# The first loads of the attention weights issued from ACT's queue, and the key weights split first

### What does this kernel compute?

```
x = x + attention(layernorm(x), ctx_768, Wq, Wk, Wv, Wout, bout)   # q = xn @ Wq, k = ctx @ Wk, v = ctx @ Wv, 8 heads
x = x + ffn(layernorm(x), Wr, rb, W1, W2, W3, Ws1, Ws2, Ws3)       # 8 routed experts, 2 per token, and a shared one
```

### What was edited?

The nine loads of the attention weights move from SP's instruction stream into ACT's, ahead of all else that ACT does. SP issues the loads that are left in their old order. ACT's hi parts of the two pieces of Wk move ahead of its copy of unit c0, those of Wv and Wq stay ahead of k0. DVE's lo parts of Wk move ahead of the statistics of x and of c0 and c1.

```diff
@@ block.sync
             load_ctx(0, 0)
             sp.dma_start(x_in[:], x_rows(0, 2)).then_inc(x_loaded, 16)
-            load_weight(Wk, 0, "k", True)
-            load_weight(Wv, 2, "v", True)
-            load_weight(Wq, 4, "q", False)
-            sp.dma_start(stage[:, 3072:4096].rearrange("p (k n) -> p k n", k=4),
-                         Wout.rearrange("(k p) n -> p k n", p=128)).then_inc(aw_in["o"], 16)
             sp.dma_start(bout_sb[:], bout.rearrange("(o d) -> o d", o=1).to_broadcast([N, D])).then_inc(bout_in, 16)
             load_ctx(1, 1)
@@ block.scalar
+            def load_weight(w, n, kind, split_rows):
+                act.dma_start(stage[:, n * 512:(n + 1) * 512], w[0:128, :]).then_inc(aw_in[kind], 16)
+                if split_rows:
+                    act.dma_start(stage[0:64, (n + 1) * 512:(n + 2) * 512], w[128:192, :]).then_inc(aw_in[kind], 16)
+                    act.dma_start(stage[64:128, (n + 1) * 512:(n + 2) * 512], w[128:192, :]).then_inc(aw_in[kind], 16)
+                else:
+                    act.dma_start(stage[:, (n + 1) * 512:(n + 2) * 512], w[128:256, :]).then_inc(aw_in[kind], 16)
+
+            load_weight(Wk, 0, "k", True)
+            load_weight(Wv, 2, "v", True)
+            load_weight(Wq, 4, "q", False)
+            act.dma_start(stage[:, 3072:4096].rearrange("p (k n) -> p k n", k=4),
+                          Wout.rearrange("(k p) n -> p k n", p=128)).then_inc(aw_in["o"], 16)
@@
             for n, name in enumerate(PROLOGUE):
-                for i in {"k0": range(6), "k1": (6, 7)}.get(name, ()):
+                for i in {"c0": (0, 1), "k0": (2, 3, 4, 5), "k1": (6, 7)}.get(name, ()):
                     split_hi(i)
@@ block.vector
             dve.memset(x1[1][:], 0.0).then_inc(x1_stored[1], 16)
+            for i in (0, 1):
+                split_lo(dve, i)
             statistics(1)
             for n, name in enumerate(PROLOGUE):
                 if name == "k0":
                     normed(1)
-                    for i in (0, 1, 4, 5):
+                    for i in (4, 5):
                         split_lo(dve, i)
```

### Where does the old version spend its time?

How to read it: one execution, slowest core, us unless ns; L and a number is a source line. 1 busy time by engine, 2 the same in 40 slices (tenths; PEclk the granted TensorE clock), 3 DMA queues, 4 the chain that set the end, 5 groups by cost and what they waited for, 6 DMA issues and landing times. The chain is left out here.

```text
span 1217.9 us, 27587 instructions
## 1 busy us (share of the span) xinstructions
PE 1142.2 (94%) x7710; PEld 1000.0 (82%) x7710; DVE 748.7 (61%) x2149; ACT 670.3 (55%) x1743; POOL 761.4 (63%) x805
## 2 busy tenths in 40 slices
PE   5889999999999999999999878999999999999993
PEld 4778888888888888888888666898888888888883
DVE  4667777787777778777777755776643333333331
ACT  4667767776776677677767544343233433343331
POOL 4779878977987897798789744666213333333332
PEclk9999999999999999999999979999999999999997
DMA  5203232132323213232321428422356336334855
GB/s 134 85 26 110 66 113 84 57 122 79 106 65 113 84 63 116 81 106 64 113 84 50 137 91 287 164 89 92 118 158 167 55 55 162 59 56 70 278 126 138
DMA packets 103761, 128.61 MB, mean 106 GB/s; under 512 B 18816, under 2 KB 71888, under 8 KB 103632
## 3 DMA queue, kind: packets, MB, share of 16 engines
q1 hardware_dynamic: 82864, 102.93, 26.2%
q0 software_dynamic: 11760, 16.06, 7.5%
q10 hardware_dynamic: 9072, 8.78, 2.5%
HBM read 77.81 MB, written 53.61 MB: 108 GB/s over the span
## 5 line engine op out<-in xcount | busy, mean ns | idle before, releaser
L513 POOL TENSOR_TENSOR probs<-probs,inv_sum 112x375 f32<-112x375 f32 x256 | 208.4, 815 | 92.2 <-DVE inv_sum L742 92.2
L600 ACT ACTIVATE probs<-bank,neg_max 112x375 f32<-112x375 f32 x256 | 147.0, 574 | 126.1 <-DVE neg_max L730 123.0
L1459 DVE TENSOR_TENSOR hT_lo<-bank,hT_hi 128x512 fp32r<-128x512 f32 x91 | 62.9, 692 | 219.3 <-ACT hT_hi L1229 219.3
L1192 POOL DMA_INDIRECT z_scratch<-stage,to_row x48 | 74.9, 1561 | 183.5 <-ACT stage L1237 134.4
L730 DVE TENSOR_REDUCE neg_max<-bank 112x1 f32<-112x375 f32 x256 | 127.7, 540 | 32.9 <-PE bank L878 32.4
L757 DVE TENSOR_TENSOR pT_lo<-bank,pT_hi 125x336 fp32r<-125x336 f32 x256 | 129.5, 506 | 27.2 <-ACT pT_hi L615 20.9
L907 PE MATMUL bank<-ident,probs 112*125 112x112 f32 x768 | 138.1, 289 | 8.2 <-POOL probs L513 8.2
L907 PEld LDWEIGHTS bank<-ident,probs 112*125 112x125 f32 x768 | 106.4, 190 | 42.9 <-issue 25.0
L1223 ACT ACTIVATE stage<-bank 128x512 f32<-128x512 f32 x91 | 54.4, 598 | 147.2 <-PE bank L1528 147.2
L479 POOL TENSOR_TENSOR v_lo<-v_raw,v_hi 125x512 fp32r<-125x512 f32 x96 | 123.4, 1285 | 7.5
L615 ACT ACTIVATE pT_hi<-bank 125x336 fp32r<-125x336 f32 x256 | 113.3, 443 | 13.3 <-PE bank L907 13.3
(11 more groups left out here) (267 smaller groups left out, 3320.2 us busy)
## 6 DMA issues: line engine op xcount, KB each, us to landing
w_split_scratch<-stage SPq DMA_DIRECT2D x16, 1536.0 KB, 6.2
ring<-w_split_scratch SPq DMA_DIRECT2D x16, 1536.0 KB, 11.8
stage<-in_L_ffn_W SPq DMA_DIRECT2D x48, 256.0 KB, 3.1
ctx_in<-in_ctx SPq DMA_DIRECT2D x32, 281.2 KB
xg<-x_sorted_scratch ACTq DMA_DIRECT2D x63, 136.0 KB, 2.2
x_in<-in_x SPq DMA_DIRECT2D x16, 224.0 KB, 4.1
x_res<-in_x SPq DMA_DIRECT2D x32, 112.0 KB, 3.0
x_scratch<-x SPq DMA_DIRECT2D x32, 112.0 KB, 1.9
```

Source lines behind the costliest of these rows:

```text
L513: pool.tensor_tensor(probs[:, s % 4, :], probs[:, s % 4, :], inv_sum[:, s:s + 1].to_broadcast([N, M]), ALU.mult).then_inc(probs_ready, 1)
L600: act.activation(probs[:, s % 4, :], S_BANK[s % 2][0:N, 0:M], ACT.Exp, bias=neg_max[:, s:s + 1], accum_out=row_sum[:, s:s + 1]).then_inc(e ...
```

### What were the times without the change?

| | |
|---|---|
| measured time, median of 3 | 1222.63 us (1221.67 to 1222.65) |
| the profiled execution's own time | 1219.67 us |
| its span in the profile | 1217.9 us |
| PE busy | 1142.2 us (94%) |
| DVE, ACT, POOL busy | 748.7, 670.3, 761.4 us |
| PE busy in the first 13.40 us | 1.49 us |
| granted TensorE clock over the span | 0.981 |

### What was expected?

The prologue's late Wk load was taken to bound the start of k0, with PE 94% busy after it. Gains of 1.0 to 2.3 us, plus up to 0.46 us, made likeliest about 2.1 us: 1220.5 us, range 1218.7 to 1222.6 us.

### Faster or slower?

Change in run time: +0.21%.

Over 39 executions of each kernel the change takes 1224.36 us (median, 1221.06 to 1228.70) and the kernel before 1222.44 us (1216.60 to 1224.40). The ratio is 1.0021, with a 95% interval of 1.0014 to 1.0028: the change makes the kernel slower, by 2.6 us (0.0021 x 1222.44), with an interval of 1.7 to 3.4 us.

A forecast was written before the change was run, and what follows sets the result against it.

The forecast's parts named there:

- Wk, issued at 0.8 us, would be there with the context or before it: Prologue: Wk arrives before or about with the context; its splits of 1.15 and 1.29 us fall largely into waiting time.
- The gain is at most 2.3 us: Start of k0: moves from 13.44 us to at best 11.13 us, when DVE finished the context; carried almost whole to the end.
- 0.46 us before k3: PE's wait before k3, because DVE finished k0 late; earlier weights take most of it away, up to 0.46 us.
- If wk_lo comes late: DVE in the prologue: wk_lo ending after 9.01 us shifts statistics and context by up to 1.29 us; gain about 1.0 us.
- The way to the other side: Shared DMA engines: context or x 3 us or more later, k0 at 14.5 us or later, about 1223.7 us; slower 0.05.

The follow-up runs named there:

- the second pair: Second profiles of the kernel before and of the whole change, both unaltered, one execution each on one chip: 1221.67 us and 1223.17 us.

### Why was the prediction wrong?

The forecast was 1220.5 us, a gain of about 2.1 us; the kernel became 2.6 us slower (ratio 1.0021, 1.0014 to 1.0028). The main cause is that the weights, issued on ACT's queue from 0.81 us on, take the DMA engines while the first context is on its way on SP's queue, and x behind it. The context, on which PE waits, lands at 13.47 and 11.54 us in two profiles, instead of 8.05 and 8.22 us; x, on which DVE waits ahead of its part of the context, lands at 14.96 and 13.28 us instead of 9.01 and 9.36 us. k0, the first product of keys, starts at 17.23 and 15.55 us instead of 13.44 and 13.69 us, 2.8 us later in the mean of the two pairs. Little behind makes it good: from the addition of the bias to the residual near 100 us to the end the kernel takes 1116.6 and 1116.8 us before and 1116.4 and 1115.7 us after (span less that time).

1. *Wk, issued at 0.8 us, would be there with the context or before it, and the context would not be later for it.* This is the step that failed: the forecast put the price of the shared DMA engines at nothing. With the issue 2.97 us earlier ACT could start on Wk only 0.56 us earlier (10.83 against 11.39 us), because the DMA engines were already the limit: from 5 to 13.5 us their share in the kernel before was 1.05 to 1.06 at 245 to 278 GB/s, and both kernels had moved 2.57 MB by 13.5 us. (Wk did come ahead of the context, but only because the context came so late.) And the context came 5.4 us later (3.3 us in the second pair). That this is the cause of the loss is shown by the whole change with the context's first loads cut so that they run on more of the engines: beside the same weights the context landed at 7.22 us, and the loss was gone (0.9994, 0.9979 to 1.0009, clear of the change's interval). What the late context and the late x cost each isn't separated: x came early with the context there, and DVE went on to it at 9.20 us without a wait. A run with only Wk on ACT's queue (512 KB in place of 2 MB beside the context) fits: the context landed at 10.44 us and k0 started at 13.71 us. Its time is not told from that of the kernel before (1.0005, 0.9991 to 1.0019), nor by itself from that of the change.

2. *Why the context suffers more than the weights.* It is a load over 125 partitions. Where such a load was in flight almost alone, in the kernel before from 16 to 17 us, the share of the DMA engines was 0.35, at 113 GB/s; from 5 to 13.5 us it was 1.05 and more. The Trainium skill, "DMA: Bandwidth & Descriptors", in the section "Why a DMA increments its semaphore by 16 and not by 1", says that a load is spread over the largest number of engines up to 16 that divides the outermost dimension of both its sides; for 125 that is worked out, as an estimate from this page, as 5 of 16, a share of 0.31, with which the trace's 0.35 agrees. The same page, under "Queues, rings and completion order", has each engine take turns between the queues that have work for it. The trace agrees: in the change from 13.5 to 17 us, with the rest of the weights on one queue and x and the second context on the other, each moved about the same, 0.22 and 0.20 MB, at a share of 0.34 together. So the last weights are late too (Wout, issued at 5.40 us, landed 12.2 us later), but Wk, at the head of its queue, was there at 10.83 us, ahead of the context. With loads over 112 and 13 partitions in place of 125, beside the same weights, the share from 3 to 5 us rose from 0.71 to 1.12 and the context came 6.25 us earlier than in the first profile of the change. That the spreading makes the difference is shown; that the crowd is on exactly five engines is inferred, since the trace has no row for a single engine.

3. *The gain is at most 2.3 us, up to where the finished context releases k0, and is carried to the end, plus up to 0.46 us before k3, the fourth product of keys.* Its carrying over failed too, even where the context was early. In the run with the context spread k0 started at 11.46 us, 1.98 us earlier than before, and yet POOL came to the residual at 30.44 us against 30.56 us. What bound the stretch behind k0 was the rest of the weights: ACT, in the order of its program, waited 1.01 us for Wq before the hi part of k0 and 1.13 us for Wout before that of k1, and v0, the first product of values, started at 18.77 us against 18.97 us. This is read from one profile; the times (0.9979 to 1.0009) don't exclude the forecast gain. The 0.46 us before k3 was itself a matter of the execution: in the second profile of the kernel before, where PE ran k0 to k3 more slowly, k3 waited for nothing. The forecast took the start of k0 for the gate and didn't follow ACT and DVE through the splits behind it, though ACT's row for Wk, with its wait of 1.34 us for a load, already said that the bytes were the limit.

4. *If wk_lo comes late, statistics and context shift by up to 1.29 us on DVE.* The mechanism is real, but didn't act in the change. With the old queue and the new order alone it cost 1.8 us (1.0015, 1.0001 to 1.0029), k0 at 15.62 us. In the whole change wk_lo, the lo part of Wk, ended at 12.77 us and DVE then waited 2.18 us for x (0.44 us in the second profile). There the new order helps: with the queue changed and the old order kept the kernel was 9.6 us slower than before (1.0079, 1.0053 to 1.0105), k0 at 22.11 us, since DVE had then to normalize x and split Wk behind the late context.

5. *The way to the other side: context or x lands 3 us or more later, about 1223.7 us.* This is what happened, by that mechanism, and slower by over 0.2% was given a chance of 0.05. Its size was put too low: k0 at 14.5 us or later and about 1.1 us lost (1223.7 against 1222.63 us), where k0 was at 17.23 and 15.55 us and 2.6 us were lost. What spoke for it was in the profile before: the stretch from 5 to 13.5 us had a DMA share of 1.05 and more, so any load that is brought forward there pushes another back.

6. *The size.* The first two profiles stand 5.4 us apart in span, twice the measured loss, the second two 1.5 us. The difference between the pairs is first that the context landed 1.9 us earlier in the second profile of the change than in the first. The rest is PE's pace: the kernel before ran 6.8 us at 1.2 GHz between 24 and 110 us in its first profile and 10.2 us in its second (which cost 1.2 us, 70.71 against 71.94 us between the same two additions to the residual), the change 10.2 and 13.6 us. How the landing is distributed over many executions stays open; two profiles give 3.3 and 5.4 us later than before.

### What carries over to other kernels?

In this case a second issuing queue saved issue time, not transfer time: where the DMA share is already near 1 it only decides whose bytes come first. So put on it what may come early without harm, and hold the rest behind the load that everything waits for. Before moving a load forward, ask what is in flight beside it, and on how many engines; here the load over 125 partitions, which kept about a third of the engines busy, was the one that lost, and cutting it into 112 and 13 mended that. And follow each engine's program past the first wait that is removed: the next in-order wait for a load may stand right behind it.

### What did the runs show of the hardware?

Two operations on SBUF of DVE took much longer while POOL worked. The normalization of x (2 pieces) took 0.74 us in the kernel before, with POOL idle, and in the change, where POOL made wv_lo from 17.21 to 19.76 us, it took 2.66 us, in the timeline of the kernel after:

```profile
17.21 2.55 POOL L311 TENSOR_TENSOR wv_lo<-stage,wv_hi 128x512 fp32r<-128x512 f32 x2
...
17.26 2.66 DVE L653 TENSOR_SCALAR xn<-x_in,mean_var,rstd 112x256 f32<-112x256 f32 x2 [0.17 <-POOL rstd L457]
```

The Trainium skill, "SBUF — State Buffer", in "SBUF: two separate sides", describes a port pair that DVE and POOL share and that one of them holds for a whole instruction; the trace agrees, as DVE's two pieces end about when POOL's two do. In the run with the queue alone, two pieces of wk_lo beside wv_lo on POOL took 2.34 us, against 1.28 us in the change. It isn't what makes the change lose, since the kernel before has the same meeting at wq_lo (2.38 us for two pieces, against 1.28 us in the change); with the queue alone it put about 2 us in front of k0.
